# Three edits to a patch-wise mixture-of-experts convolution: the order of transfers on SyncE's queue, the first reads on two queues, one patch copy on VectorE

### What does this kernel compute?

```python
patched = patchify(gn(x), 8)                 # (B*25, C, 10, 10)
logits = patched.mean(axis=(2, 3)) @ Wg + bg
probs = softmax(logits)
routing = one_hot(argmax(logits), E) * probs
outs = relu(conv3x3(patched, Wexp[e]) + bexp[e])   # for each expert e
out = x + unpatchify(sum_e routing[:, e] * outs[e])
```

### What does the change do?

Three things change. First, in each turn of SP's queue the load of x and the store of the group before stand between the reads of part 0's upper tap and that part's copies, and the store is one transfer of 512 KB, where there were two halves; only the last group is still stored in halves. The counts that wait for stores are set to match. Second, of the twelve first reads six are issued by SP and six by ACT, and ACT issues them ahead of its first weight copies. Third, the windows of group 1 are copied by VectorE, before its `selection(0)`, and ACT issues their write behind its first weight copies.

```diff
+FIRST_SP = [(0, b) for b in range(GI)] + [(1, 0), (1, 1)]
+FIRST_ACT = [(1, 2), (1, 3)] + [(2, b) for b in range(GI)]
...
-            read_first(sp, range(TAPS - 1))
+            read_first(sp, FIRST_SP)
...
             for g in range(GROUPS):
+                if g + 1 < GROUPS:
+                    read_upper(g + 1, 0)
                 if g > 0 and g + 3 < GROUPS:
                     if g + 3 >= XB:
-                        sp.wait_ge(out_stored, 32 * (g + 3 - XB + 1))
+                        sp.wait_ge(out_stored, 16 * (g + 3 - XB + 1))
                     load_x(g + 3)
+                if g > 0:
+                    store(g - 1)
                 if g + 1 < GROUPS:
-                    read_upper(g + 1, 0)
                     shift(sp, g + 1, 0)
-                if g > 0:
-                    stores(g - 1)
-                if g + 1 < GROUPS:
                     read_upper(g + 1, 1)
                     read_upper(g + 1, 2)
                     shift(sp, g + 1, 1)
                     shift(sp, g + 1, 2)
...
             probability(0)
+            dve.wait_ge(normalised, 2)
+            dve.wait_ge(windows_written, 16)
+            nc.vector.tensor_copy(*patches_of_image()).then_inc(windows_ready, 1)
             selection(0)
...
             exponent(0)
-            windows(1)
-            write_windows(1)
+            read_first(act, FIRST_ACT)
             act.wait_ge(pairs_laid, 3)
             act.wait_ge(index_ready, 1)
             copies(0, 0)
-            read_first(act, [TAPS - 1])
+            write_windows(1)
             for lot in range(1, LOTS - 1):
                 copies(0, lot)
```

More of the change, by code:

```diff
@@ L123, in pick_rows, with read_first @@
                 skip_runtime_bounds_check_because="VectorE holds the index between 0 and the table's last pair")[1]
-        def read_first(engine, kys):
+        def read_first(engine, pieces):
             engine.wait_ge(windows_written, 16)
[L127 to L133, removed]
+            for ky, b in pieces:
+                rows = bass.AP(XG, ky * KEPT + b * NP * PATCH, [[ROWS * KEPT, C], [PATCH, PART[1] * LOT], [1, TAP]])
+                source = windows_dram[0].rearrange("(b n j) w -> b j n w", b=GI, j=C)[b]
+                tail = ky == TAPS - 1 and b >= GI - TAPS + 1
+                engine.dma_start(rows, source[:, 0:PART[1] * LOT, ky * WIN:ky * WIN + TAP]
+                                 ).then_inc(lower_loaded[0] if tail else first_loaded, 16)
         def shift(engine, g, part):
@@ L142, in shift, with patches_of_image @@
                 engine.dma_start(rows, source).then_inc(lower_loaded[part], 16)
+        def patches_of_image():
+            return (WIND[:].rearrange("p (v h r s) -> p v h r s", v=NB, h=NB, r=WIN),
+                    bass.AP(XN, 0, [[PITCH * PITCH, 128], [PS * PITCH, NB], [PS, NB], [PITCH, WIN], [1, WIN]]))
         def lay_even(e):
@@ L168, in read_upper, with store, store_half @@
                     sp.dma_start(rows, source[:, first:last]).then_inc(upper_loaded[part], 16)
[L170 to L174, removed]
+            def store(g):
+                sp.wait_ge(out_ready, 2 * (g + 1))
+                sp.dma_start(out_rows[g], XT[g % XB][:]).then_inc(out_stored, 16)
+            def store_half(g, q):
+                sp.wait_ge(out_ready, 2 * g + q + 1)
+                sp.dma_start(out_rows[g][:, q * HALF:(q + 1) * HALF],
+                             XT[g % XB][:, q * HALF:(q + 1) * HALF]).then_inc(out_stored, 16)
             load_x(0)
@@ L199, in _ @@
                     shift(sp, g + 1, 2)
-            stores(GROUPS - 1)
-            sp.wait_ge(out_stored, 32 * GROUPS)
+            for q in range(2):
+                store_half(GROUPS - 1, q)
+            sp.wait_ge(out_stored, 16 * (GROUPS + 1))
         @block.gpsimd
@@ L419, in windows @@
                     act.wait_ge(windows_written, 16 * g)
[L420 to L423, removed]
+                nc.scalar.copy(*patches_of_image()).then_inc(windows_ready, 1)
             def copies(g, lot):
```

### What does the profiler show before the change?

The page is one execution under the profiler, slowest core; times in us unless marked ns, Lnnn a source line. Parts: engine busy times, 40 slices in busy tenths (PEclk is TensorE's granted clock), DMA queues, the critical chain, the costliest instruction groups (busy, mean ns, idle before and its releaser), DMA issues.

```text
span 198.0 us, 11469 instructions
## 1 busy us (share of the span) xinstructions
PE 107.0 (54%) x4894; PEld 102.4 (52%) x4894; DVE 118.9 (60%) x270; ACT 91.9 (46%) x253; POOL 76.0 (38%) x236
## 2 busy tenths in 40 slices
PE   0004106865742937886733973771919863981940
PEld 0003106855642926885733963771919753980940
DVE  3796921661598366756793559937791492294164
ACT  2687345847552675245922465268434604430000
POOL 0850367355303670248034440356136605571000
PEclk9999999797996695569696799697696998899695
DMA  5984998293889678995899697977996879598402
GB/s 206 460 355 138 324 256 277 80 323 103 253 283 327 210 281 245 393 311 218 232 360 347 193 297 256 351 232 297 270 387 175 316 184 329 199 264 285 166 0 106
DMA packets 41553, 50.93 MB, mean 257 GB/s; under 512 B 31136, under 2 KB 33312, under 8 KB 40480
## 3 DMA queue, kind: packets, MB, share of 16 engines
q1 hardware_dynamic: 38560, 37.93, 60.9%
q10 hardware_dynamic: 2976, 12.82, 16.8%
HBM read 17.32 MB, written 14.43 MB: 160 GB/s over the span
## 4 chain that ended last, share of the span: by engine, by line
SPq 40%; DMA 29%; PE 9%; DVE 8%; issue 5%; ACTq 4%; ACT 4%; DVEq 0%
SPq L168 24%; DMA XG<-windows 23%; SPq L142 9%; PE conv_bank L513 8%; SPq L173 5%; DMA XG<-XG 4%; ACTq L121 2%; DMA XT<-x 2%; SPq L158 2%; ACT WS L431 2%; DVE STATS L255 1%; ACTq L132 1%; ACT WIND L420 1%; DVE BLK L327 1%; DVE WP L350 1%
## 5 line engine op out<-in xcount | busy, mean ns | idle before, releaser
L513 PE MATMUL conv_bank<-XG,WS 128*32 128x64 f32 x4800 | 95.7, 254 | 59.7 <-DMA XG<-XG 49.4
L513 PEld LDWEIGHTS conv_bank<-XG,WS 128*32 128x32 f32 x4800 | 91.4, 133 | 62.0 <-DMA XG<-XG 51.2
L212 POOL COPY WS<-WP 128x192 f32 x200 | 62.4, 358 | 96.8 <-issue 60.3
L431 ACT COPY WS<-WP 128x192 f32 x200 | 54.7, 348 | 75.2 <-issue 39.6
L320 DVE STREAM_TRANSPOSE YT<-conv_bank 128x320 f32<-128x320 f32 x40 | 19.8, 503 | 27.5 <-PE conv_bank L513 27.5
L255 DVE BATCH_NORM_STATS2 STATS<-XT 128x6 f32<-128x512 f32 x16 | 10.2, 680 | 15.7 <-DMA XT<-x 15.7
L420 ACT COPY WIND<-XN 128x2500 f32<-128x2500 f32 x8 | 19.0, 2375 | 0.2
L327 DVE STREAM_TRANSPOSE BLK<-YT 128x1024 f32<-128x1024 f32 x8 | 18.2, 2276 | 1.1
L495 PE MATMUL logit_bank<-GATE,CONST 128*100 128x8 f32 x40 | 5.8, 253 | 19.3 <-DVE GATE L285 19.3
L495 PEld LDWEIGHTS logit_bank<-GATE,CONST 128*100 128x100 f32 x40 | 4.9, 188 | 20.2 <-issue 15.4
L271 DVE TENSOR_REDUCE ROWSUM<-XN 128x136 f32<-128x1360 f32 x8 | 12.2, 1527 | 0.0
(11 more groups left out here) (36 smaller groups left out, 49.4 us busy)
## 6 DMA issues: line engine op xcount, KB each, us to landing
XG<-XG SPq DMA_DIRECT2D x30, 490.0 KB, 3.7
windows<-WIND ACTq DMA_DIRECT2D x8, 1250.0 KB, 5.4
XG<-windows SPq DMA_DIRECT2D x60, 125.0 KB, 3.9
XT<-x SPq DMA_DIRECT2D x8, 512.0 KB, 6.7
out<-XT SPq DMA_DIRECT2D x16, 256.0 KB
XG<-XG SPq DMA_DIRECT2D x16, 240.0 KB, 3.8
XG<-windows SPq DMA_DIRECT2D x32, 62.5 KB
XG<-ones ACTq DMA_DIRECT2D x1, 1250.0 KB, 10.9
```

Of the source, the lines that this page charges most:

```text
L212: last = nc.gpsimd.tensor_copy(WS[:, at % RING, ACT_PAIRS + i, :], WP[:, bass.ds(index[i], PAIR)])
L431: last = nc.scalar.copy(WS[:, at % RING, i, :], WP[:, bass.ds(index[i], PAIR)])
L513: last = nc.tensor.matmul(o, WS[:, lot, n % LOT * 2 + b // 2, column:column + C], taps, start=kx == 0, stop=kx == TAPS - 1)
```

### How long did it take before?

| | |
|---|---|
| median of 3 runs | 199.62 us (199.05 to 201.73) |
| the profiled execution | 199.84 us |
| its span, first to last instruction | 198.0 us |
| busy: PE, DVE, ACT, POOL | 107.0, 118.9, 91.9, 76.0 us |
| mean granted TensorE clock | 0.843 of full speed |
| bytes moved by transfers | 50.93 MB, 257 GB/s over the span |

### Did it help?

The changed kernel took 195.12 us in the median of 4 runs (192.22 to 197.42), the kernel before 200.42 us in 4 runs (199.05 to 201.73). The forecast was 188.1 us, with a range of 181.5 to 196.5. The time lies inside the range and the sign is right, but the gain is not 11.7 us: the profiled execution went from 199.84 to 194.34 us, 5.5 us, and the ratio says 7.2 us of 200.4.

What follows compares the result with a forecast made beforehand. SP's queue turn was taken to bound the kernel, nearly full DMA engines second. Gains of 9.3 us (g=1 to 4) and 2.7 us (g=5, 6), less 0.3, gave 199.84 - 11.7 = 188.1 us; range 181.5 to 196.5.

Steps and rivals of the forecast that it cites:

- the start: First reads and windows on ScalarE: loads for lot 1 between 1.4 us earlier and 1.7 us late, taken as 0.
- the cost of the copies: Part 0's copies behind x and store: costed at nothing; even 2.7 us late, lot 0 had over 3 us room.
- a wait for lot 3: SP's reads of part 1 wait for TensorE's lot 3, going out 1.8 us earlier, not 2.1: 0.3 us subtracted.
- A second step: DMA engines in nearly full turns: a turn shortens only by idle time filled, so 12.0 us, not the chain's 18.3.
- rival 2: SP's idle stretch: only half the gap can be filled, remaining bytes push the copies back; 193.9 us, chance 0.24.
- the term of the full turns: Turns g=1 to 4: x and store fill the DMA engines' idle gap, 2.7 + 2.2 + 2.1 + 2.3 = 9.3 us.
- The term for x: x moved behind part 0's reads: fills the gap with the store (2.7 us together); by the chain, stand 0.75 us shorter.
- The first one: Rival for SP's turn: DMA engines don't cap the gain, the chain's 18.3 us comes true; 181.5 us, chance 0.10.
- The third: Rival at VectorE: x lands too late, delaying routing, picks and SP's next reads; up to 206.5 us, chance 0.10.
- The 0.7 us I had to spare: VectorE's statistics and transposes end at 114.4, before routing gets the logits at 115.08; x's later arrival costed at 0.
- the last of the signs of error: TensorE: the forecast is wrong if its wait for copies grows; no size given.
- The sign of error for L255: The forecast is wrong if L255 or the probability shows waits over 2 us more than before in every turn.

Runs made afterwards that it cites:

- queue_only: Kernel before with only SP's turn changed (x and one store between reads and copies), start as before: 192.47 us, ratio 0.958 to the kernel before.
- start_only: Kernel before with only the start changed, SP's turn and its two half stores as before: 201.0 us, ratio 1.004 to the kernel before.
- picks_later: Changed kernel with the picks of the next group behind lot 1 instead of lot 0: 188.86 us, ratio 0.939 to the kernel before.
- warm: Changed kernel with 20 unused matmuls behind the logits of each turn: 190.94 us, ratio 0.946 to the kernel before.
- halves_in_gap: Changed kernel with two half stores instead of one at the new place: 191.83 us, ratio 0.959 to the kernel before.
- x_ahead: Changed kernel with x loaded ahead of part 0's reads again, only the store between reads and copies: 193.11 us, ratio 0.964 to the kernel before.
- store_behind: Changed kernel with the store issued behind part 0's copies, x still between reads and copies: 197.01 us, ratio 0.985 to the kernel before.
- queue_picks_warm: Changed kernel with the old start, picks behind lot 1 and 20 unused matmuls behind each turn's logits: 189.34 us, ratio 0.944 to the kernel before.
- both_behind: Changed kernel with x and the store both issued directly behind part 0's copies: 204.42 us, ratio 1.024 to the kernel before.

### Why the forecast held in sign and range, and where it failed

**The reading of the bound was right.** SP's turn set the pace, and the DMA engines were the second bound. The stretch of idle DMA engines existed and was filled for the most part: the shares of 0.29 to 0.38 in the short windows of turns g=1 to 4 became 0.79 to 0.86 in windows as short. That the whole gain comes from SP's turn and none from the start is shown by `queue_only` and `start_only`. For the start the forecast took 0 between -1.4 and +1.7 us; measured is 0 to +1.6. The reason given (the probability of group 1 behind lot 0) is the one that the PE rows show. The 1.4 us that ScalarE was to gain by lot 1 were not there, though: its weight copies for that lot started at 26.88 us, where they had started at 27.00.

**The term that failed** is the cost of the copies: "lot 0 has room ... over 3 us later", costed at nothing. The room was real in the old schedule, but it was room against SP's arrival at the next reads, and the change itself brings that arrival forward. Each us that SP's turn gained ate it. In turn g=3 SP was done with its copies at 121.33 and waited until 124.19 for lot 1, 2.9 us. Not all of that was there to be had, since the DMA engines were full in that wait (the window from 120.60 above); the turns of `picks_later` are some 1.9 us shorter than those of the changed kernel. On top of it the copies landed later, by 1.1 us in this turn and 0.5 in the mean of the four, and lots 0 and 1 took 3.43 and some 3.3 us in place of 1.88 and 1.84 (in this turn; in g=1 lots 0 and 1 had been at the lower clock before, in g=2 and g=4 lot 0 had). TensorE's idle time had moved: it had stood for 6.09 us ahead of lot 2 and 0.72 ahead of lot 0, and now ran lots 1 to 4 in one piece and stood for 6.4 to 7.8 us ahead of lot 0, the one that SP waits behind. I had looked for a wait for lot 3 (0.3 us); the wait that came was for lot 1. That the loop through lot 1 was in fact a limit is shown by `picks_later` and `warm`, which touch nothing but this loop and bring the ratio from 0.964 to 0.939 and 0.946, clear of its interval.

A second step failed with it: "A turn whose engines are nearly always busy becomes shorter only by idle time that is filled". It takes the busy time as fixed, and in the changed kernel the same transfers kept the engines busy for some 3 us longer. About half of the 6.3 us of idle time that were taken out of the four turns came back in this way.

So the range held by some luck. The measured gain, 5.5 us in the profiled pair and 7.2 by the ratio, is outside the 9 to 14 us that I gave the even chance, and the upper end of the range was set by rival 2, whose reason did not come true.

**Where the 5.5 us of the profiled pair lie.** By the first read of part 0 in each turn, 0.5 us are gained by turn g=1 (59.59 for 60.06), 2.3 us in the four turns with x, 0.2 us in the turn after, and 2.5 us from there to the end. The forecast was 9.0 us in the four turns and 2.7 us behind them. So the term of the full turns was too large, by a factor of four in this pair. The 2.7 us behind them agree only in sum: the two turns with a store alone gained 0.2 and 1.0 us, and the other 1.5 came after SP's last copies, where no transfer had been moved into a wait. Single profiles vary here: in `halves_in_gap`, which is nearly the same program, the four turns lasted 19.75 us each, 8.8 us less in all than before, but its turn g=5 took 20.1 us where it had taken 17.2, so that 5.9 us are left over the five. I can't say what throws a run to one or the other.

**The term for x was not there on top of the store's.** I had counted x's bytes as part of what fills the gap (2.7 us for both, 1.35 for the store) and 0.75 us of a shorter stand before the copies. `x_ahead` is as fast as the change, and in the changed kernel SP's stand before the copies is 3.75 us, longer than the 3.11 before (4.3 against 3.8 in the mean of the four turns). `store_behind` against `start_only` shows that x fills the stretch as well when the store is not there. What of the x bytes stretched that stand I cannot show; ScalarE's write of windows, issued at 120.54 in the next turn and at about 100 in this one, runs at the same time. Whether x's place would count in a kernel with late picks was not tried.

**The rivals.** The first one, no cap by the DMA engines at 181.5 us, falls as far as it was tried: from the first read of one turn to that of the next, the four turns with x took 21.95 us each in the kernel before (60.06 to 147.86), 21.4 in the changed one, 19.5 in `picks_later` and 19.3 in `queue_picks_warm`, where the count by the chain would need 18.4 and the shares are at 0.95 already. By the ceiling of 435 GB/s that the Trainium skill gives (page "DMA: Bandwidth & Descriptors", section "Specifications") there would be room at 314 to 318 GB/s; the trace shows next to none, with shares of 0.95 and 0.96. The second came close in time (193.9) but for another reason, since the gap was filled by four fifths and not by half. The third, x too late for VectorE, was the thin place that it was called: x took 5.1 us from issue to statistics, the routing was late by 5 us, and 2.5 us of slack at the picks (117.10 to 119.64) covered it. One place further down the queue, in `both_behind`, the wait for the probability is real and the kernel slower than before. The 0.7 us I had to spare were gone in the changed kernel without harm, since the probability has slack of its own ahead of the end of lot 0, and lot 0 itself came later; I had not counted that.

**Signs.** The reads of part 1 at once behind the copies, the first lot by 26, the longer idle time behind it, and the share of 0.9 in whole turns (0.91 to 0.94) came true. That the copies would stand within 2.6 us of the last read, and the statistics start before lot 4's end, did not; the last of the signs of error, TensorE's wait for copies that grows, did come, in the form of longer single waits (6.4 to 7.8 us at lot 0) with a smaller sum (43.2 us for 49.4). The sign of error for L255 nearly came too: VectorE's waits for x grew by 2.2, 3.6, 1.7 and 2.9 us in turns g=1 to 4, over 2 us in three of the four.

### What carries over to other kernels?

A transfer that nobody waits for is best issued where the issuing queue stands in a wait anyway and the DMA engines run dry; look for that place in the share of the DMA engines in short windows, not over the program. Slack that a trace shows on a neighbouring engine is slack against the present schedule: before costing a delay at nothing, subtract from the slack what the change itself gains, and follow the loop once around in the new order. And when one wait is removed, ask of each engine which piece of work it does between being released and releasing the next; work that could stand behind the release may then be worth moving (here the picks, from between lots 0 and 1 to behind lot 1: 2.5 points of the ratio, where the change had given 3.6).

### What did the runs show that was not expected?

- An issue saved on SP came back behind it: with one store less, the next eight reads took 6.46 us to issue in place of 5.40.
- At the changed kernel's new place two half stores were as good as one (0.959 and 0.964, intervals overlapping); one issue more in a wait cost nothing that can be measured.
- TensorE ran lots 1 to 4 in one piece, and its idle time gathered ahead of lot 0, which was then in the chain: behind 6.4 to 7.8 us of idle time the granted clock was 0.50, and a lot of 120 passes took 3.43 us in place of 1.88. Its busy time over the program hardly changed (107.0 and 107.7 us). Unused matmuls in that stretch brought the clock back to 1.00 of full speed, but were worth something only while lots 0 and 1 were in the chain.
- The same 50.93 MB kept the DMA engines busy for 154 us in the kernel before and for 157 us in the changed one.
- Over whole turns with 400-byte reads and 3920-byte copies in them, the kernels with late picks have shares of 0.92 to 0.98, at 309 to 320 GB/s. That is how near to full these transfers came here.
